# In the three sum passes of a graph network, one gathered tile in 64 is fetched row by row from SyncE

## The chip, the cores and the metric

The kernel runs on one core of one Trainium2 chip. The metric is the device time of one execution in microseconds (us). Three runs of the kernel before took 6132.98, 6137.14 and 6137.98 us; the median is 6137.14 us.

## The reference, cut to what matters

A network of four graph layers runs over 6250 nodes with 128 features and 106,250 directed edges, which come sorted by destination. Each layer adds its result to x. Layers 0 and 3 are attention layers with 4 heads (a softmax over the edges that enter a node). Layers 1 and 2 are sums; their core is

```python
# layer 1, twice (8 edge types); h: 6250 x 128
xt  = einsum('nd,rde->rne', h, W)                    # a table: one row per (node, type)
agg = segment_sum(xt[edge_type_8, src], dst, 6250)   # 106,250 rows fetched and summed
h   = relu(agg + h @ SW + b)
# layer 2, once (2 edge types)
msg = where(edge_type_2 == 0, h[src] @ Wd.T + bd, h[src] @ Wc.T + bc)
out = relu(segment_sum(msg, dst, 6250) + h @ Ws.T + bs)
```

So there are three sums in all. In each, for every edge, one row of 128 floats (512 bytes) is fetched from a table by a number that is src times the count of types, plus the type, and rows with one destination are added.

## The kernel before, in words

The program is a chain of stages with a barrier of all engines between them: `setup`, then five times `dense` (a product that writes a table to DRAM) followed by a pass over the edges, then `finish`. Passes 0 and 4 are attention passes (`gat_pass`), passes 1, 2 and 3 are sum passes (`sum_pass`). Only the sum passes are changed, with a little of `setup`.

The edges are padded to 832 tiles of 128 edges. A tile has one edge on each of the 128 partitions. `rows` (SBUF) has 64 slots for tiles; a pass makes 13 rounds (`ROUNDS`) of 64 tiles. A round has 8 batches (`BATCHES`) of 8 tiles (`BT`) and 16 quads of 4 tiles (`QT`).

In a sum pass each engine walks the rounds in its own loop, and semaphores set the order:

- GpSimd (`gather`, L607 to L620) waits for a batch until its indices are in (`idx_in[k]`) and until TensorE has used the same slots in the round before (`multiplied`). Then it issues 8 indirect DMAs (L617), one for each tile; each takes 128 indices from `idx_slot` and fetches 128 rows. Each DMA adds 16 to `rows_in[k]`.
- SyncE (L661 to L665) waits in each round, batch by batch, until the batch's rows are in (`rows_there`) and then issues `feed` (L604), one DMA that brings the next round's 8 columns of indices into `idx_slot`.
- TensorE (L670 to L682) waits for `rows_there` ahead of every second quad. A quad is 4 products of a tile's rows by a 0/1 matrix `s_mat` that VectorE has built from the destinations (L636); the last one adds 1 to `multiplied`.
- VectorE (L684 to L694) builds `s_mat` and adds each product into `acc`, at a column that it reads from `base_row` into registers (L642, four values a quad).

`setup` has SyncE load the edge arrays (`edge_loads`, L181) and then the weights (`loads`, L183), in program order on one queue, and 16 small attention columns (L188). VectorE makes the index arrays there: `idx_rel` = 8·src + type (L238), `idx_typ` = 2·src + type (L240). A barrier ends it after the products of L281 and L282, which wait for the last small columns.

Of the kernel before, what the change touches and what calls it, by code (L numbers as in the profile page):

```python
# [26 lines left out]
P = 128  # L27
N = 6250
E = 106250
D = 128  # L30
H = 4
R = 8
KT = 2
# [3 lines left out]
NP = NB * P  # L37
# [3 lines left out]
BT = 8  # L41
SLOTS = 2 * GT
NT = 832
NQ = NT // 4
ROUNDS = NT // SLOTS
BATCHES = SLOTS // BT
QT = 4
SLOT_QUADS = SLOTS // QT
NO_NODE = 1 << 14
AP = 3 * H  # L50
BIG = 1.0e38
# [7 lines left out]
i32 = mybir.dt.int32  # L59
ALU = mybir.AluOpType  # L60
# [3 lines left out]
def build(nc, a, out):  # L64

    ctx = ExitStack()
    with ctx:
        def sb(name, shape, dt=f32):
            return ctx.enter_context(nc.sbuf_tensor(name, shape, dt))

        def sem(name):
            return ctx.enter_context(nc.semaphore(name))
# [3 lines left out]
        def settle(engine):  # L76

            engine.sem_inc(settled, 1)
# [3 lines left out]
        tab_rel1 = nc.dram_tensor("tab_rel1", (NP * R, D), f32).ap()  # L82
        tab_rel2 = nc.dram_tensor("tab_rel2", (NP * R, D), f32).ap()
        tab_typ = nc.dram_tensor("tab_typ", (NP * KT, D), f32).ap()
# [2 lines left out]

        x_nm = sb("x_nm", [P, NB, D])
        acc = sb("acc", [P, NP])
        den = sb("den", [H, NP])  # L90
        rows = sb("rows", [P, SLOTS, W0])
        idx_slot = sb("idx_slot", [P, SLOTS], i32)
        idx_src = sb("idx_src", [P, NT], i32)
        idx_rel = sb("idx_rel", [P, NT], i32)
        idx_typ = sb("idx_typ", [P, NT], i32)
        dst_rel = sb("dst_rel", [P, NT])
# [27 lines left out]
        flat = ps[:, :, :].rearrange("p b c -> p (b c)")  # L124


        def setup():
            sx = ExitStack()
            with sx:
                def tmp(name, shape, dt=f32):  # L130
                    return sx.enter_context(nc.sbuf_tensor(name, shape, dt))
# [5 lines left out]
                part_hf = tmp("part_hf", [P, 1])  # L137
                first = tmp("first", [P, P])
                dst_i = tmp("dst_i", [P, NT], i32)
                dst_f = tmp("dst_f", [P, NT])  # L140
                rel_i = tmp("rel_i", [P, NT], i32)
                typ_i = tmp("typ_i", [P, NT], i32)
                base_f = tmp("base_f", [P, NT])
                base_i = tmp("base_i", [P, NT], i32)
                last_i = tmp("last_i", [1, NT + 1], i32)
                first_i = tmp("first_i", [1, NT + 1], i32)
                att0 = tmp("att0", [P, 2 * H])
                att3 = tmp("att3", [H * C3, 2 * H])
                w0t = tmp("w0t", [P, D])
# [2 lines left out]
                loaded_att, pool_done, made, link, folded = (sem("loaded_att"), sem("pool_done"), sem("made"),  # L152
                                                             sem("dve_link"), sem("folded"))
# [2 lines left out]
                    (rel_i[:, :], a["edge_type_8"]), (typ_i[:, :], a["edge_type_2"]),  # L156
                    (first_i[:, :], a["dst_row"][:, 1:1 + (NT + 1) * P].rearrange("o (t e) -> o t e", e=P)[:, :, 0]),
                    (last_i[:, :], a["dst_row"][:, 0:(NT + 1) * P].rearrange("o (t e) -> o t e", e=P)[:, :, 0]),
                ]
                loads = [  # L160
                    (x_nm[:, :, :], a["x"].rearrange("(b p) f -> p b f", p=P)),
# [14 lines left out]
                with nc.Block() as block:  # L176
# [32 lines left out]
                    def _(dve):  # L209
# [16 lines left out]
                        for own, shift in ((own_head0, 5), (own_head3, 4)):  # L226
# [12 lines left out]
                                                       ALU.mult, ALU.add)  # L239
                        nc.vector.scalar_tensor_tensor(idx_typ[:, :], idx_src[:, :], float(KT), typ_i[:, :],  # L240
                                                       ALU.mult, ALU.add)
                        nc.vector.tensor_tensor(carry_row[:, :], last_i[:, 0:NT], last_i[:, 1:NT + 1], ALU.not_equal)
                        nc.vector.tensor_tensor(same_row[:, :], first_i[:, 0:NT], first_i[:, 1:NT + 1],
                                                ALU.not_equal)
                        nc.vector.tensor_scalar(base_row[:, :], first_i[:, 0:NT], float(N), None, ALU.min)
                        nc.vector.tensor_copy(dst_f[:, :], dst_i[:, :]).then_inc(made, 1)
                        dve.wait_ge(made, 1)
                        nc.vector.tensor_scalar(carry_row[:, :], carry_row[:, :], -BIG, None, ALU.mult)
                        nc.vector.tensor_scalar(same_row[:, :], same_row[:, :], -BIG, None, ALU.mult)
# [2 lines left out]
                        dve.wait_ge(made, 2)  # L252
                        nc.vector.tensor_scalar(block_row[:, :], block_row[:, :], float(AP), None, ALU.mult)
                        dve.wait_ge(folded, 1)
                        nc.vector.tensor_scalar(base_f[:, :], flat[:, 0:NT], float(N), None,
                                                ALU.min).then_inc(link, 1)
                        dve.wait_ge(link, done + 1)
                        nc.vector.tensor_tensor(dst_rel[:, :], dst_f[:, :], base_f[:, :], ALU.subtract)
                        nc.vector.tensor_copy(base_i[:, :], base_f[:, :]).then_inc(link, 1)
                        dve.wait_ge(link, done + 2)  # L260
                        nc.vector.tensor_scalar(base_i[:, :], base_i[:, :], 7, None, ALU.logical_shift_right)
                        nc.vector.tensor_scalar(dst_i[:, :], dst_i[:, :], 7, None,
# [332 lines left out]
        s_mat = sb("s_mat", [P, 2, QT, P])  # L595
        idx_in = [sem(f"idx_in{k}") for k in range(BATCHES)]
        rows_in = [sem(f"rows_in{k}") for k in range(BATCHES)]
        multiplied = sem("multiplied")
        added = sem("added")
        s_ready = sem("s_ready")  # L600

        def feed(sp, index, q, k):

            sp.dma_start(idx_slot[:, k * BT:(k + 1) * BT],  # L604
                         index[:, bass.ds(q * SLOTS + k * BT, BT)]).then_inc(idx_in[k], 16)

        def gather(pool, n, table, width, used, before):  # L607


            with pool.Fori(0, ROUNDS) as q:  # L610
                for k in range(BATCHES):
                    pool.wait_ge(idx_in[k], (n * ROUNDS + 1) * 16 + q * 16)
                    settle(pool)
                    pool.wait_ge(used, before + q * SLOT_QUADS + (k + 1) * (BT // QT))
                    settle(pool)
                    for j in range(k * BT, (k + 1) * BT):
                        nc.gpsimd.indirect_dma_start(  # L617
                            out=rows[:, j, 0:width], out_offset=None, in_=table[:, :],
                            in_offset=bass.IndirectOffsetOnAxis(ap=idx_slot[:, j:j + 1], axis=0),
                        ).then_inc(rows_in[k], 16)  # L620

        def rows_there(engine, n, q, k):

            engine.wait_ge(rows_in[k], (n * ROUNDS + 1) * 16 * BT + q * 16 * BT)

        def credits(n, pe, dve):

# [25 lines left out]
                dve.wait_ge(added, n * NT + 2 * QT + g * QT + k)  # L653
                add(k, firsts[k]).then_inc(added, 1)

        def sum_pass(n, table, index):

            with nc.Block() as block:
                @block.sync
                def _(sp):  # L660
                    with sp.Fori(0, ROUNDS - 1) as q:  # L661
                        for k in range(BATCHES):
                            rows_there(sp, n, q, k)
                            feed(sp, index, q + 1, k)

                @block.gpsimd
                def _(pool):
                    gather(pool, n, table, D, multiplied, n * NQ)

                @block.tensor  # L670
                def _(pe):
                    with pe.Fori(0, ROUNDS) as q:
                        for j in range(SLOT_QUADS):
                            g = q * SLOT_QUADS + j
                            if j % (BT // QT) == 0:
                                rows_there(pe, n, q, j // (BT // QT))
                            pe.wait_ge(s_ready, n * NQ + g + 1)
                            pe.wait_ge(added, n * NT + (g + 1) * QT)
                            for k in range(QT):
                                last = nc.tensor.matmul(ps[:, j % 2, k * P:(k + 1) * P], rows[:, j * QT + k, 0:D],  # L680
                                                        s_mat[:, j % 2, k, :], start=True, stop=True)
                            last.then_inc(multiplied, 1)  # L682

                @block.vector  # L684
                def _(dve):
                    with dve.Fori(0, ROUNDS) as q:
                        for j in range(-1, SLOT_QUADS):
                            if j + 1 < SLOT_QUADS:
                                build_s(dve, n, q * SLOT_QUADS + j + 1, (j + 1) % 2).then_inc(s_ready, 1)
                            if j >= 0:  # L690
                                def add(k, first):
                                    at = acc[:, bass.ds(first, P)]
                                    return nc.vector.tensor_tensor(at, at, ps[:, j % 2, k * P:(k + 1) * P], ALU.add)  # L693
                                add_quad(dve, n, q * SLOT_QUADS + j, add)  # L694
# [546 lines left out]
        dense(0, "x", wx0, W0, tab_gat0, idx_src, heads=H)  # L1241
        gat_pass(0, 0, tab_gat0, W0, C0, own_head0)
        dense(1, "gat", w_rel[0], R * D, tab_rel1, idx_rel, loop=w_loop[0], loop_bias=bias_loop[0])
        sum_pass(1, tab_rel1, idx_rel)
        dense(2, "inner", w_rel[1], R * D, tab_rel2, idx_rel, loop=w_loop[1], loop_bias=bias_loop[1])
        sum_pass(2, tab_rel2, idx_rel)
        dense(3, "sum", w_typ, KT * D, tab_typ, idx_typ, row_bias=bias_typ, loop=w_self, loop_bias=bias_self)
        sum_pass(3, tab_typ, idx_typ)
        dense(4, "sum", wx3, W3, tab_gat3, idx_src, heads=H, clear=True)
        gat_pass(4, 1, tab_gat3, W3, C3, own_head3)  # L1250
        finish()
# [40 lines left out]
```

## Time and profile before

| What | us |
|---|---|
| median of three runs (6132.98 to 6137.98) | 6137.14 |
| span of the profiled execution, first to last instruction | 6125.8 |
| GpSimd busy | 4153.3 (68%) |
| TensorE products / VectorE busy | 2884.1 / 2884.3 (47% each) |
| ScalarE busy | 806.2 (13%) |

A run's time holds more than its span: 11.3 us between the span and the median here. GpSimd's busy time is that of its indirect DMAs: 4160 of them, 832 in each of five passes. The span is a chain of stages, so a share of the whole span says little. The sum passes lie between 1421 and 2495, 2609 and 3683, and 3775 and 4846 us from the start of the span, the attention passes in 90 to 1250 and 4905 to 6060 us, and the products that write the tables between them. The granted TensorE clock was 0.643 of full speed over the span.

### The profile page before, as it was taken

Reading aid. Unit: us, or ns where it says so; the run is one execution under the profiler, and the core shown is the slowest. Engines: PE = TensorE matmul, PEld = TensorE weight load, DVE = VectorE, ACT = ScalarE, POOL = GpSimd, SP = SyncE. Lnnn points to the kernel's source line nnn. Section 1 sums busy time; section 2 is a strip of 40 time slices with the busy share of each in tenths; the row PEclk is TensorE's granted clock in tenths of the full one; section 3 lists DMA queues with packets and bytes.
Section 4 is the critical chain, followed back from the end, with each engine's and each line's share of the span. In section 5 each row is a group of like instructions: output and inputs, shape, how many; then the busy total and the mean of one; then the engine's idle time right before and its main releaser. Section 6 shows DMA issues by size and latency. Waiting matters only on the chain. (4 is left out here: it accounts for less than half of the span.)

```text
span 6125.8 us, 75709 instructions
## 1 busy us (share of the span) xinstructions
PE 2884.1 (47%) x15390; PEld 2348.7 (38%) x15391; DVE 2884.3 (47%) x9271; ACT 806.2 (13%) x1888; POOL 4153.3 (68%) x4170
## 2 busy tenths in 40 slices
PE   4566666674333333733333335333333545545456
PEld 2444444443333333433333334333333434444445
DVE  4676767763333333333333334333333445656556
ACT  3222222131000000300000002000000222222220
POOL 3777777605777777177777772777777477777772
PEclk7787777786565666855566557655566656665665
DMA  3222222222222222422222222222222111111111
GB/s 90 54 52 54 53 53 53 46 116 95 52 51 52 52 51 52 180 53 51 52 52 51 52 51 61 52 54 52 52 52 52 41 29 29 29 29 28 29 28 32
DMA packets 267823, 331.85 MB, mean 54 GB/s; under 512 B 156267, under 2 KB 186091, under 8 KB 267563
## 3 DMA queue, kind: packets, MB, share of 16 engines
q0 software_dynamic: 133120, 249.04, 17.9%
q1 hardware_dynamic: 134458, 80.64, 4.3%
q14 instruction: 224, 1.83, 0.1%
q8 instruction: 21, 0.34, 0.0%
HBM read 259.44 MB, written 67.79 MB: 53 GB/s over the span
## 5 line engine op out<-in xcount | busy, mean ns | idle before, releaser
L617 POOL DMA_INDIRECT rows<-tab_rel,idx_slot x1664 | 1620.7, 974 | 845.7 <-issue 839.0
L617 POOL DMA_INDIRECT rows<-tab_gat,idx_slot x1664 | 1717.0, 1032 | 663.5 <-issue 640.3
L680 PE MATMUL ps<-s_mat,rows 128*128 128x128 f32 x4992 | 1149.0, 423 | 2084.8 <-DMA rows<-tab_rel,idx_slot 1391.1
L680 PEld LDWEIGHTS ps<-s_mat,rows 128*128 128x128 f32 x4992 | 1070.7, 326 | 2162.8 <-issue 2162.8
L693 DVE TENSOR_TENSOR acc<-acc,ps 128x128 f32 x2496 | 721.1, 289 | 2069.9 <-PE ps L680 1790.6
L617 POOL DMA_INDIRECT rows<-tab_typ,idx_slot x832 | 807.5, 971 | 355.5 <-issue 351.8
L1035 PE MATMUL ps<-s_mat,g_weighted 128*128 128x128 f32 x3328 | 684.2, 369 | 171.8 <-DVE s_mat L636 171.2
L636 DVE TENSOR_TENSOR s_mat<-iota,dst_rel 128x512 f32<-128x512 f32 x1040 | 710.1, 686 | 64.3 <-issue 43.1
L1035 PEld LDWEIGHTS ps<-s_mat,g_weighted 128*128 128x128 f32 x3328 | 589.5, 266 | 244.0 <-issue 208.0
L1008 DVE TENSOR_TENSOR acc<-acc,ps 128x128 f32 x1664 | 476.8, 287 | 123.2 <-PE ps L1039 22.5
L953 ACT ACTIVATE g_dist<-ps,neg_p 128x512 f32<-128x512 f32 x416 | 285.9, 687 | 1526.0 <-PE ps L898 1502.0
L382 ACT ACTIVATE p_y<-acc 128x128 f32 (+1 forms) x100 | 24.4, 301 | 2158.3 <-PEq L568 2158.3
L833 DVE TENSOR_TENSOR g_z<-g_ad_s,rows 128x128 f32<-128x128 f32 x52 | 15.2, 292 | 587.4 <-DMA rows<-tab_gat,idx_slot 587.4
L1039 PE MATMUL ps<-s_mat,g_e_e 128*4 128x128 f32 x1664 | 272.6, 320 | 0.0
L922 PE MATMUL ps<-ident,g_logit 128*128 128x128 f32 x52 | 24.7, 475 | 518.1 <-DVE g_logit L836 518.1
L957 ACT ACTIVATE g_s_t<-g_dist 128x512 bf16<-128x512 f32 x416 | 262.1, 630 | 13.4
L898 PE MATMUL ps<-g_mod_b,pick 128*128 128x128 bf16 x1664 | 205.7, 263 | 104.1 <-DVE g_mod_b L783 97.6
L985 DVE TENSOR_TENSOR g_weighted<-rows,g_e_e 128x512 f32<-128x512 f32 (+1 forms) x416 | 227.5, 547 | 4.3 <-ACT g_scale L973 4.3
L1012 DVE TENSOR_TENSOR den<-den,ps 4x128 f32 x832 | 223.3, 268 | 3.2 <-issue 3.2
L922 PEld LDWEIGHTS ps<-ident,g_logit 128*128 128x128 f32 x52 | 9.5, 182 | 529.8 <-DVE g_logit L836 529.8
L503 PE MATMUL ps<-w_rel,p_hid_t 128*128 128x512 f32 x400 | 192.6, 605 | 8.1 <-ACT p_hid_t L396 8.1
L914 PE MATMUL ps<-ad_nm,g_s_t 128*128 x1664 | 147.6, 186 | 85.3 <-DVE g_ad_e L816 75.1
(154 smaller groups left out, 2370.9 us busy)
## 6 DMA issues: line engine op xcount, KB each, us to landing
tab_rel<-p_stage SPq DMA_DIRECT2D x100, 512.0 KB
rows<-tab_gat,idx_slot POOLq DMA_INDIRECT x1664
rows<-tab_rel,idx_slot POOLq DMA_INDIRECT x1664
rows<-tab_typ,idx_slot POOLq DMA_INDIRECT x832
tab_typ<-p_stage SPq DMA_DIRECT2D x50, 128.0 KB
g_dtm_i<-in_dst_row SPq DMA_DIRECT2D x52, 65.0 KB, 2.3
idx_slot<-idx_src SPq DMA_DIRECT2D x208, 4.0 KB, 1.7
idx_slot<-idx_rel SPq DMA_DIRECT2D x208, 4.0 KB, 1.7
```

The source lines that it names most:

```text
L617: nc.gpsimd.indirect_dma_start(out=rows[:, j, 0:width], out_offset=None, in_=table[:, :], in_offset=bass.IndirectOffsetOnAxis(ap=idx_slot[ ...
L636: return nc.vector.tensor_tensor(s_mat[:, slot, :, :], iota[:, :].unsqueeze(1).to_broadcast([P, QT, P]), dst_rel[:, bass.ds(g * QT, QT)].u ...
L680: last = nc.tensor.matmul(ps[:, j % 2, k * P:(k + 1) * P], rows[:, j * QT + k, 0:D], s_mat[:, j % 2, k, :], start=True, stop=True)
L693: return nc.vector.tensor_tensor(at, at, ps[:, j % 2, k * P:(k + 1) * P], ALU.add)
L898: last = nc.tensor.matmul(bc_ps[:, t * P:(t + 1) * P], pick[:, k * QT + t, :], mod_b[:, :], start=True, stop=True)
L953: nc.scalar.activation(dist[:, :], bc_ps, ACT.Abs, bias=neg_p[:, 0:1]).then_inc(c["dist_ready"], 1)
L957: nc.scalar.activation(s_t[:, k % 2, :], dist[:, :], ACT.Relu, bias=1.0, scale=-1.0).then_inc(c["st_ready"], 1)
L985: nc.vector.tensor_tensor(weighted[:, j % 2, :, 0:HC].rearrange("p t (h c) -> p t h c", h=H), rows[:, tiles, 0:HC].rearrange("p t (h c) -> ...
L1008: return nc.vector.tensor_tensor(at, at, ps[:, j % 2, k * P:(k + 1) * P], ALU.add)
L1012: return nc.vector.tensor_tensor(at, at, ps[0:H, 2 + j % 2, k * P:(k + 1) * P], ALU.add)
L1035: last = nc.tensor.matmul(ps[:, j % 2, k * P:(k + 1) * P], weighted[:, j % 2, k, :], s_mat[:, j % 2, k, :], start=True, stop=True)
L1039: last = nc.tensor.matmul(ps[0:H, 2 + j % 2, k * P:(k + 1) * P], e_e[:, b, j * QT + k, :], s_mat[:, j % 2, k, :], start=True, stop=True)
```

## The change

In passes 1, 2 and 3 the tile in slot 63 (the last of each round) is no longer gathered by GpSimd. SyncE loads that tile's 128 row numbers, 8 at a time, from SBUF into registers and issues for each of them one DMA that copies one row of 512 bytes from the table to its partition of the slot, 16 rows ahead of each of its eight waits of a round. A new semaphore `rows_sp` counts them; TensorE waits for it ahead of quad 15. SyncE begins a round's rows when `multiplied` tells that the round before has been used up. GpSimd makes 63 gathers a round, 7 in the last batch.

```diff
+SP_SLOT = SLOTS - 1
+SP_BATCH = BATCHES - 1
+SP_STEP = P // BATCHES
+SP_LOAD = 8
...
+                    (row_src[:, :, :], by_slot(a["src_row"])), (row_t8[:, :, :], by_slot(a["edge_type_8_row"])),
+                    (row_t2[:, :, :], by_slot(a["edge_type_2_row"])),
...
+                        nc.vector.scalar_tensor_tensor(row_rel[:, :, :], row_src[:, :, :], float(R), row_t8[:, :, :],
+                                                       ALU.mult, ALU.add)
+                        nc.vector.scalar_tensor_tensor(row_typ[:, :, :], row_src[:, :, :], float(KT), row_t2[:, :, :],
+                                                       ALU.mult, ALU.add)
...
                     for j in range(k * BT, (k + 1) * BT):
+                        if j in by_sp:
+                            continue
                         nc.gpsimd.indirect_dma_start(
...
+        def per_round(n, k):
+            return BT - 1 if k == SP_BATCH and n in (1, 2, 3) else BT
...
+        def sp_rows(sp, n, q, table, index_row, k):
+            if k == 0:
+                sp.wait_ge(multiplied, n * NQ + SLOT_QUADS + q * SLOT_QUADS)
+            for lo in range(k * SP_STEP, (k + 1) * SP_STEP, SP_LOAD):
+                _, at = nc.values_load_multi_w_load_instructions(
+                    index_row[0:1, bass.ds(q, 1), lo:lo + SP_LOAD].rearrange("o q e -> o (q e)"),
+                    engines=(mybir.EngineType.SP,), min_val=0, max_val=table.shape[0] - 1,
...
+                for e in range(SP_LOAD):
+                    sp.dma_start(rows[lo + e:lo + e + 1, SP_SLOT, 0:D], table[bass.ds(at[e], 1), :]).then_inc(rows_sp, 16)
+        def sp_rows_there(engine, n, q):
+            engine.wait_ge(rows_sp, ((n - 1) * ROUNDS + 1) * 16 * P + q * (16 * P))
...
                     with sp.Fori(0, ROUNDS - 1) as q:
                         for k in range(BATCHES):
+                            sp_rows(sp, n, q, table, index_row, k)
                             rows_there(sp, n, q, k)
                             feed(sp, index, q + 1, k)
+                    for k in range(BATCHES):
+                        sp_rows(sp, n, ROUNDS - 1, table, index_row, k)
...
                             if j % (BT // QT) == 0:
                                 rows_there(pe, n, q, j // (BT // QT))
+                            if j == SP_SLOT // QT:
+                                sp_rows_there(pe, n, q)
```

`setup` also loads the row numbers' parts onto partition 64 (three DMAs of 13 x 128 numbers, ahead of the weights in SyncE's queue), and VectorE makes `row_rel` and `row_typ` from them. To find room, `den` becomes partitions 0 to 3 of a tile `low_rows` whose partition 64 holds the two, and four scratch arrays of `setup` move into `rows`, which is not yet in use.

## Rows read from the trace of the kernel before

**Rows 1.** The page's costliest groups: line, operation, count, busy, mean ns, idle before.
```profile
L617 POOL DMA_INDIRECT rows<-tab_rel,idx_slot x1664 | 1620.7, 974 | 845.7 <-issue 839.0
```

**Rows 2.** Busy time by stretch, the first sum pass.
```profile
1421.00:2492.00 1071.00, 383.14 (x1662) 357.15 (x1663) 366.66 (x1035) 0.00 (x0) 810.39 (x832) 0.58 0.21 51
```

**Rows 3.** Line 617 in each sum pass: duration ns min/median/max, first and last start.
```profile
L617 POOL DMA_INDIRECT rows<-tab_rel,idx_slot x832: 940/944/1465, 1422.0 to 2484.7; - x167
...
L617 POOL DMA_INDIRECT rows<-tab_rel,idx_slot x832: 940/944/1465, 2609.9 to 3672.5; - x167
...
L617 POOL DMA_INDIRECT rows<-tab_typ,idx_slot x832: 940/944/1465, 3775.7 to 4835.5; - x167
```

**Rows 4.** Who waited for whom: us in total, times, longest.
```profile
PE ps L680 <- DMA rows<-tab_rel,idx_slot: 1391.1, 208, 20.7
```

**Rows 5.** The same for SyncE's queue.
```profile
SPq L604 <- DMA rows<-tab_rel,idx_slot: 1846.8, 192, 12.7
```

**Rows 6.** Order of time, first sum pass's start: start, us, what, idle before.
```profile
1431.15 0.94 POOL L617 DMA_INDIRECT rows<-tab_rel,idx_slot  x1 [0.30 <-issue]
1432.39 0.95 POOL L617 DMA_INDIRECT rows<-tab_rel,idx_slot  x1 [0.30 <-issue]
...
1433.97 3.78 PE L680 MATMUL ps<-s_mat,rows 128*128 128x128 f32 x16 [20.70 <-DMA rows<-tab_rel,idx_slot]
```

**Rows 7.** The same at that pass's end.
```profile
2484.67 0.94 POOL L617 DMA_INDIRECT rows<-tab_rel,idx_slot  x1 [0.30 <-issue]
2488.87 3.78 PE L680 MATMUL ps<-s_mat,rows 128*128 128x128 f32 x16 [8.31 <-DMA rows<-tab_rel,idx_slot]
```

**Rows 8.** Line 587, register-addressed table writes: duration ns min/median/max.
```profile
L587 SPq FUSED_REGOPS  x250: 37/37/57, 49.7 to 4902.0; - x125
...
L587 SPq MOVE tab_rel<-p_stage x100: 29/29/38, 1287.3 to 2602.6; - x100
L587 SPq DMA_DIRECT2D tab_rel<-p_stage x100: 332/332/361, 1287.4 to 2602.7; - x100
```

**Rows 9.** Lines 580, 300 and 296, SyncE's other DMAs from DRAM to SBUF.
```profile
L580 SPq DMA_DIRECT2D p_primer<-in_L_gnn_bias x5: 228/244/253, 42.9 to 44.1; - x5
...
L300 SPq DMA_DIRECT2D den<-inv_rows x2: 265/272/278, 1262.2 to 6068.4; - x2
...
L296 SPq DMA_DIRECT2D folded_den<-den_rows x2: 339/340/341, 1256.8 to 6063.1; - x2
```

**Rows 10.** SyncE in order of time: the last of 16 small columns.
```profile
38.95 0.42 SPq L188 DMA_DIRECT2D att<-in_L_gnn_att_src  x1
39.41 0.42 SPq L188 DMA_DIRECT2D att<-in_L_gnn_att_dst  x1
```

**Rows 11.** Line 604, the feeds.
```profile
L604 SPq FUSED_REGOPS  x480: 46/46/77, 102.4 to 5933.0; - x160
...
L604 SPq DMA_DIRECT2D idx_slot<-idx_rel x208: 485/486/604, 1415.0 to 3593.2; - x104
...
DMA to landing us min/median/max: 1.7/1.7/3.5
```

**Rows 12.** Lines 642 and 907: four registers loaded from SBUF.
```profile
L642 DVEq TENSOR_LOAD <-base_row x1040: 339/344/604, 143.3 to 6056.7; - x174
...
L907 PEldq TENSOR_LOAD <-block_row x416: 327/332/521, 94.1 to 5997.2; - x139
```

**Rows 13.** The setup in order of time.
```profile
10.27 11.47 SPq L183 DMA_DIRECT2D wx<-in_L_gnn_W  x1
...
16.88 1.02 DVE L238 SCALAR_TENSOR_TENSOR idx_rel<-idx_src,rel_i 128x832 int32<-128x832 int32 x1
...
41.31 0.56 PE L281 MATMUL ps<-att,w0t 128*128 128x8 f32 x2 [16.42 <-DMA att<-in_L_gnn_att_dst]
```

**Rows 14.** The page's DMA queues: packets, MB, share of 16 engines.
```profile
q1 hardware_dynamic: 134458, 80.64, 4.3%
```

More of the change, by code:

```diff
@@ L48 @@
 SLOT_QUADS = SLOTS // QT
+SP_SLOT = SLOTS - 1
+SP_BATCH = BATCHES - 1
+SP_STEP = P // BATCHES
+SP_LOAD = 8
+SIDE = 64
 NO_NODE = 1 << 14
@@ L89, in build @@
         acc = sb("acc", [P, NP])
-        den = sb("den", [H, NP])
+        low_rows = sb("low_rows", [P, NP])
+        den = low_rows[0:H, :]
+        row_rel, row_typ = (low_rows[SIDE:SIDE + 1, m * ROUNDS * P:(m + 1) * ROUNDS * P].bitcast(i32)
+                            .rearrange("o (q e) -> o q e", e=P) for m in range(2))
         rows = sb("rows", [P, SLOTS, W0])
@@ L139, in setup @@
                 dst_i = tmp("dst_i", [P, NT], i32)
-                dst_f = tmp("dst_f", [P, NT])
                 rel_i = tmp("rel_i", [P, NT], i32)
                 typ_i = tmp("typ_i", [P, NT], i32)
-                base_f = tmp("base_f", [P, NT])
                 base_i = tmp("base_i", [P, NT], i32)
@@ L146, in setup @@
                 first_i = tmp("first_i", [1, NT + 1], i32)
+                by_slot = lambda t: t.rearrange("o (q s e) -> o q s e", s=SLOTS, e=P)[:, :, SP_SLOT, :]
+                spare = rows[:, :, :].rearrange("p s w -> p (s w)")
+                dst_f, base_f = spare[:, 0:NT], spare[:, NT:2 * NT]
+                row_src, row_t8, row_t2 = (
+                    spare[SIDE:SIDE + 1, 2 * NT + m * ROUNDS * P:2 * NT + (m + 1) * ROUNDS * P].bitcast(i32)
+                    .rearrange("o (q e) -> o q e", e=P) for m in range(3))
                 att0 = tmp("att0", [P, 2 * H])
@@ L245, in _ @@
                         nc.vector.tensor_scalar(base_row[:, :], first_i[:, 0:NT], float(N), None, ALU.min)
-                        nc.vector.tensor_copy(dst_f[:, :], dst_i[:, :]).then_inc(made, 1)
+                        nc.vector.tensor_copy(dst_f, dst_i[:, :]).then_inc(made, 1)
                         dve.wait_ge(made, 1)
@@ L254, in _ @@
                         dve.wait_ge(folded, 1)
-                        nc.vector.tensor_scalar(base_f[:, :], flat[:, 0:NT], float(N), None,
+                        nc.vector.tensor_scalar(base_f, flat[:, 0:NT], float(N), None,
                                                 ALU.min).then_inc(link, 1)
                         dve.wait_ge(link, done + 1)
-                        nc.vector.tensor_tensor(dst_rel[:, :], dst_f[:, :], base_f[:, :], ALU.subtract)
-                        nc.vector.tensor_copy(base_i[:, :], base_f[:, :]).then_inc(link, 1)
+                        nc.vector.tensor_tensor(dst_rel[:, :], dst_f, base_f, ALU.subtract)
+                        nc.vector.tensor_copy(base_i[:, :], base_f).then_inc(link, 1)
                         dve.wait_ge(link, done + 2)
@@ L597, in build @@
         rows_in = [sem(f"rows_in{k}") for k in range(BATCHES)]
+        rows_sp = sem("rows_sp")
         multiplied = sem("multiplied")
@@ L605, in feed, with gather @@
                          index[:, bass.ds(q * SLOTS + k * BT, BT)]).then_inc(idx_in[k], 16)
-        def gather(pool, n, table, width, used, before):
+        def gather(pool, n, table, width, used, before, by_sp=()):
             with pool.Fori(0, ROUNDS) as q:
@@ L620, in gather @@
                         ).then_inc(rows_in[k], 16)
+        def per_round(n, k):
+            return BT - 1 if k == SP_BATCH and n in (1, 2, 3) else BT
         def rows_there(engine, n, q, k):
-            engine.wait_ge(rows_in[k], (n * ROUNDS + 1) * 16 * BT + q * 16 * BT)
+            earlier = sum(per_round(m, k) for m in range(n)) * ROUNDS
+            engine.wait_ge(rows_in[k], (earlier + per_round(n, k)) * 16 + q * (16 * per_round(n, k)))
+        def sp_rows(sp, n, q, table, index_row, k):
[5 more added lines that the diff above has]
+                    engines=(mybir.EngineType.SP,), min_val=0, max_val=table.shape[0] - 1,
+                    skip_runtime_bounds_check_because="a node's number and an edge's type, both bounded by the inputs")
+                for e in range(SP_LOAD):
+                    sp.dma_start(rows[lo + e:lo + e + 1, SP_SLOT, 0:D], table[bass.ds(at[e], 1), :]).then_inc(rows_sp, 16)
+        def sp_rows_there(engine, n, q):
+            engine.wait_ge(rows_sp, ((n - 1) * ROUNDS + 1) * 16 * P + q * (16 * P))
         def credits(n, pe, dve):
@@ L654, in add_quad, with sum_pass @@
                 add(k, firsts[k]).then_inc(added, 1)
-        def sum_pass(n, table, index):
+        def sum_pass(n, table, index, index_row):
             with nc.Block() as block:
@@ L662, in _ @@
                         for k in range(BATCHES):
+                            sp_rows(sp, n, q, table, index_row, k)
                             rows_there(sp, n, q, k)
                             feed(sp, index, q + 1, k)
+                    for k in range(BATCHES):
+                        sp_rows(sp, n, ROUNDS - 1, table, index_row, k)
                 @block.gpsimd
                 def _(pool):
-                    gather(pool, n, table, D, multiplied, n * NQ)
+                    gather(pool, n, table, D, multiplied, n * NQ, (SP_SLOT,))
                 @block.tensor
@@ L1243, in build @@
         dense(1, "gat", w_rel[0], R * D, tab_rel1, idx_rel, loop=w_loop[0], loop_bias=bias_loop[0])
-        sum_pass(1, tab_rel1, idx_rel)
+        sum_pass(1, tab_rel1, idx_rel, row_rel)
         dense(2, "inner", w_rel[1], R * D, tab_rel2, idx_rel, loop=w_loop[1], loop_bias=bias_loop[1])
-        sum_pass(2, tab_rel2, idx_rel)
+        sum_pass(2, tab_rel2, idx_rel, row_rel)
         dense(3, "sum", w_typ, KT * D, tab_typ, idx_typ, row_bias=bias_typ, loop=w_self, loop_bias=bias_self)
-        sum_pass(3, tab_typ, idx_typ)
+        sum_pass(3, tab_typ, idx_typ, row_typ)
         dense(4, "sum", wx3, W3, tab_gat3, idx_src, heads=H, clear=True)
@@ L1267 @@
         arrays[name] = edges(host[name], fill)
+    for name in ("src", "edge_type_2", "edge_type_8"):
+        arrays[name + "_row"] = np.concatenate([host[name], np.zeros(NT * P - E, host[name].dtype)]).reshape(1, -1)
     ends = np.full((1, (NT + 1) * P + 2), NO_NODE, host["dst"].dtype)
```

## The prediction, as put on record before the change was run

> **What bounds the kernel now.** I read the page's costliest groups first. GpSimd's gathers lead, and their idle time is put down to "issue", so the engine itself is the pace [rows 1]. The reader should next see by stretch where that holds: in the first sum pass GpSimd is busy 810 of 1071 us, TensorE and VectorE 383 and 367 [rows 2] (the other two passes read alike). The list of waits says who follows whom: TensorE waits 208 times for gathered rows, 6.7 us each, twice for each of the 104 batches of a pass [rows 4]. In order of time the gathers start every 1.25 us, 0.94 busy and 0.30 between [rows 6].
>
> So a sum pass lasts as long as its 832 gathers. Over a whole pass a gather costs (2484.7 - 1422.0)/831 = 1.279 us, in the third pass 1.275 [rows 3]; mean 1.278. A round of 64 is 81.8 us. SyncE meanwhile stands in waits: 1846.8 us in 192 waits, 9.6 us of every batch's 10.2 [rows 5].
>
> **What is removed.** One gather in 64, 13 x 3 = 39 in all: 39 x 1.278 = 49.8 us. Nothing else of GpSimd's changes, so this is the most that can be gained. A round of 63 is 80.5 us. The gain is paid out only while SyncE's 128 rows of a round come in less time than that.
>
> **What a row costs SyncE.** The trace has no one-row DMA with a register address. Each needs a register computation, a move (both stand in front of the register-addressed table writes, 37 and 29 ns [rows 8]) and the DMA's issue. Between two of SyncE's instructions lie 0.04 us: the small columns start 0.46 apart and take 0.42 [rows 10]. For the issue the bounds are far apart. A DMA of one number into one partition takes 0.244, one into four partitions 0.272, one into 128 partitions 0.340 [rows 9]; columns issued back to back take 0.42 [rows 10]. I take 0.34: it is the middle, equals the whole-tile load from a DRAM table, and is next to the 0.332 of the only register-addressed table DMAs [rows 8, 9]. A row is then 0.077 + 0.069 + 0.38 = 0.526 us, within 0.43 to 0.61.
>
> The Trainium skill ("DMA: Bandwidth & Descriptors", on why a DMA increments its semaphore by 16) says that software can cut a contiguous one-dimensional copy into a multiple of 16 so that it runs on up to 16 engines, where a single number runs on one. By it the one-partition price of 0.244 is not this row's, and the 16-engine prices of 0.34 to 0.42 are; no run here shows a 512-byte row.
>
> **SyncE's round, added up.**
> - Rows: 128 x 0.526 = 67.3 us.
> - Register loads: 16 of eight values. Four values take 0.344 on VectorE, 0.332 on TensorE [rows 12]. Eight cost between the same (all latency) and twice that, 0.33 to 0.69; I take 0.43, nearer to latency since the rows hardly differ. With an address computation and two gaps 0.556; 16 of them 8.9 us.
> - Feeds: 0.046 + 0.486 + two gaps = 0.61 [rows 11]; seven lie on the path, 4.3 us, the eighth behind the last row's landing.
> - The turn of the round: SyncE may start the next only when TensorE has used the slot. A small transfer lands 1.7 us after its issue begins [rows 11], 1.3 after it ends; the last quad is half of 3.78 us for a batch [rows 6], 1.9; signals 0.3 (an estimate). 3.5 us.
> - Sum: 84.0 us, against 80.5 for the gathers and 81.8 before.
>
> SyncE becomes the bound, by little. For one batch: 16 rows and two loads are 9.5 us in a wait of 9.6.
>
> **A pass.** In the first round SyncE keeps step (9.5 + 0.6 against 10.2 a batch). Batch 6 is in at 55 x 1.278 + 2.8 = 73.1 (2.8 from its last gather's start to TensorE's start [rows 6]); then a feed, 9.5 us of rows, 1.3 and 2.2 to the end of the last quad: 86.7. Eleven rounds of 84.0 follow, and a last one without feeds, 79.7: 1090.4 us. Before, from first gather to last quad: 2488.87 + 3.78 - 1421.97 = 1070.7 [rows 6, 7]. That is 19.7 a pass, 59 for three.
>
> **What else moves.**
> - The SyncE wait for `multiplied`: queued behind it are the round's rows and feeds. GpSimd needs a feed only a round after the batch that SyncE waited for, so 10 us of lateness is hidden behind 80 us; while SyncE leads the pace GpSimd waits for used slots and not for indices.
> - TensorE's wait ahead of quad 15: behind it are the next round's quads. Those are in SBUF by then and TensorE is busy 383 of 1071 us [rows 2], so it catches up.
> - DMA engines: at 4.3% of 16 engines' span for 134458 packets [rows 14] a packet takes 31 ns. Were every row 16 packets, a round would have 2048, or 4 us on each of 16 engines in 84 us, beside a DMA share of 0.21 [rows 2]. Hidden; without that cover each batch would land under 1 us later, which a pace of issue does not show.
> - Setup: three more DMAs of 0.4 to 0.5 us stand in SyncE's queue ahead of the weights, and the products that end the stage wait for the last DMA in that queue [rows 13]. The stall of 11.47 us there may swallow them; 0 to 2 us, I take 1.5. VectorE's two products of 1664 numbers take twice 1.02 each, 4.1 us, hidden behind TensorE's wait of 16.4 us for the same DMAs [rows 13].
>
> Sum on the profiled execution: 6125.8 + 59 + 1.5 = 6186 us of span. Adding the 11.3 us by which the median run exceeds this span gives **6198 us**, 1.0% slower.
>
> **Rivals.**
> - *SyncE keeps pace, the gathers stay the bound.* It needs a pass's 12 turning rounds below 81.0 us, a row below (81.0 - 16.7)/128 = 0.502 us, an issue below 0.316. For it: one- and four-partition DMAs took 0.244 and 0.272 [rows 9]. Against it: the register-addressed DMAs took 0.332 [rows 8]. At 0.244 SyncE needs 0.43 x 128 + 16.7 = 71.7 us, its last rows land 1 us after batch 7, which nobody needs for a round, and the whole 49.8 is gained: 6137.1 - 49.8 + 1.5 = **6089 us**. The sign turns at a row of 0.513, an issue of 0.327.
> - *The issue backs up.* Small transfers from DRAM issued in a run took 0.42 [rows 10]. If a row does too, it is 0.606 and the round 94.3; a pass is 13 x 94.3 - 4.3 = 1221.6, 151 more than before, and the time 6137 + 453 + 1.5 = **6592 us**. Against it: there nothing stands between two DMAs, here 0.15 us of register work, and the run of columns starts one every 0.46 us, more often than my rows.
> - *Register loads at twice four values*: 0.69 instead of 0.43, 4.2 us a round, 12 x 3 x 4.2 = 150 more: **6349 us**. The trace's loads differ by 17 ns at most in their minimum and median between engines [rows 12], which speaks for a fixed latency.
>
> The Trainium skill (same page, its table of latencies) puts a floor of about 600 ns under a register load. The trace's medians of 0.344 and 0.332 [rows 12] lie below it and decide here; by the page the loads would add 16 x 0.17 = 2.7 us a round, 98 us in all.
>
> **How the numbers follow.** SyncE sets the pace by a little: 0.50, and its own range is 6130 to 6300 (20 ns on a row are 12.3 x 3 x 2.6 = 95 us); of this 0.07 is within 0.2%, about what a measurement of this kernel can tell from no change (12 us). The gathers stay the bound: 0.30, all faster. The issue backs up: 0.14. Dear register loads: 0.06. So faster 0.30, same 0.07, slower 0.63. The range goes from 6080, under the first rival, to 6500, which leaves out the backed-up issue and little else.
>
> **What would show it.** SyncE's one-row DMAs with a median near 0.34 and starts 0.53 apart. GpSimd waiting at each batch 7 for TensorE, some 3 us a round, with its round at 84 us instead of 81.8. TensorE's longest wait ahead of quad 15, for SyncE's rows. Register loads near 0.43. If instead GpSimd's gathers follow each other at 1.25 us through the turn of every round, with rounds of 80.5 us, the row was cheaper than 0.50 us and the first rival holds; with row starts at 0.6 us, the second.

## The result and the profile after

The changed kernel takes 6094.61 us (median of four, 6089.32 to 6103.45) against 6135.06 us. The ratio is 0.994, with a 95% interval of 0.9926 to 0.9954: it is faster by 28 to 45 us. The forecast was 6198 us, slower by 1.0%, because SyncE would set the pace of the sum passes. It does not. GpSimd's gathers still do, and what came is the first rival of the prediction, with 40 us of its gain of 48.

First the page's costliest groups of the kernel after (columns as in [rows 1]; the second row is the third sum pass):

```profile
L638 POOL DMA_INDIRECT rows<-tab_rel,idx_slot x1638 | 1603.0, 979 | 837.5 <-issue 828.0
...
L638 POOL DMA_INDIRECT rows<-tab_typ,idx_slot x819 | 806.1, 984 | 349.6 <-issue 342.9
```

There are 39 gathers fewer and the idle time is still "issue": nobody keeps GpSimd waiting. But the mean of a gather rose from 974 to 979 ns against [rows 1]. The gathers by pass (columns as in [rows 3]):

```profile
L638 POOL DMA_INDIRECT rows<-tab_rel,idx_slot x819: 940/944/1453, 1416.4 to 2467.9; - x164
...
L638 POOL DMA_INDIRECT rows<-tab_rel,idx_slot x819: 940/944/1463, 2593.7 to 3641.1; - x164
...
L638 POOL DMA_INDIRECT rows<-tab_typ,idx_slot x819: 940/944/1466, 3742.8 to 4796.8; - x164
```

From first to last start the passes take 1051.5, 1047.4 and 1054.0 us; [rows 3] give 1062.7, 1062.6 and 1059.8. That is 32.2 us of the 38.3 by which the span fell (6125.8 to 6087.5). The rest is in stages that were not changed, where executions differ by as much.

Now the step on which the forecast stood, SyncE's row (line 662: register computation, move, DMA; duration ns min/median/max) and its load of eight registers (line 657):

```profile
L662 SPq FUSED_REGOPS  x4992: 37/37/47, 1416.4 to 4788.7; - x200
L662 SPq DMA_DIRECT2D rows<-tab_rel x3328: 224/225/339, 1416.5 to 3632.9; - x196
...
L657 SPq TENSOR_LOAD <-low_rows x624: 690/712/925, 1415.6 to 4785.0; - x156
```

The issue of a row takes 0.225 us, where 0.34 was forecast; register work is as in [rows 8] (a move is 29 ns here too). The starts of neighbouring rows lie 0.409 us apart, 0.424 on average. A load takes 0.71 where 0.43 was forecast.

SyncE in order of time, a batch of a round and the next one's rows (start, us, what; the rows are merged, with the batch's second load among them):

```profile
1502.32 7.32 SPq L662 DMA_DIRECT2D rows<-tab_rel  x16
1509.88 0.54 SPq L623 DMA_DIRECT2D idx_slot<-idx_rel  x1
1511.61 7.31 SPq L662 DMA_DIRECT2D rows<-tab_rel  x16
```

A batch starts every 9.3 us here, against 10.2 of the gathers. SyncE's waits show what is left of its idle time (us in total, times, longest):

```profile
SPq L623 <- DMA rows<-tab_rel,idx_slot: 102.4, 108, 4.2
SPq L623 <- DMA rows<-tab_typ,idx_slot: 55.3, 53, 4.2
```

157.7 us in 39 rounds, 4 us of a round of 81.0, where it had been 9.6 us a batch [rows 5]. SyncE keeps pace, but narrowly. The queue's packets tell how a row travels (columns as in [rows 14]):

```profile
q1 hardware_dynamic: 144520, 83.23, 4.5%
```

10,062 more than before for 4992 rows: two packets a row, one of 512 bytes and one of 4 in the trace (the other 78 are of the three new DMAs in `setup`). It went as one piece and was not cut.

### The profile page after: what moved, and what is told of

Its sections match the earlier page's. It is cut to its first block and busy times, and to the rows that moved or that the text cites. A ratio compares the mean times of both kernels' runs of the same rounds, so it can differ in the third digit from the quotient of the medians.

```text
span 6087.5 us, 92014 instructions
## 1 busy us (share of the span) xinstructions
PE 2907.5 (48%) x15390; PEld 2365.7 (39%) x15391; DVE 2885.5 (47%) x9273; ACT 806.1 (13%) x1888; POOL 4128.0 (68%) x4131
## 5 line engine op out<-in xcount | busy, mean ns | idle before, releaser
L638 POOL DMA_INDIRECT rows<-tab_rel,idx_slot x1638 | 1603.0, 979 | 837.5 <-issue 828.0
L727 PE MATMUL ps<-s_mat,rows 128*128 128x128 f32 x4992 | 1166.3, 428 | 2035.3 <-DMA rows<-tab_rel,idx_slot 1269.9
L1004 ACT ACTIVATE g_s_t<-g_dist 128x512 bf16<-128x512 f32 x416 | 262.0, 630 | 13.1
L1059 DVE TENSOR_TENSOR low_rows<-low_rows,ps 4x128 f32 x832 | 224.2, 269 | 6.7 <-issue 6.7
L961 PEld LDWEIGHTS ps<-ad_nm,g_s_t 128*128 128x128 bf16 x1664 | 119.2, 108 | 166.6 <-issue 152.6
```

Of the source, the lines that this page charges most:

```text
L638: nc.gpsimd.indirect_dma_start(out=rows[:, j, 0:width], out_offset=None, in_=table[:, :], in_offset=bass.IndirectOffsetOnAxis(ap=idx_slot[ ...
L1004: nc.scalar.activation(s_t[:, k % 2, :], dist[:, :], ACT.Relu, bias=1.0, scale=-1.0).then_inc(c["st_ready"], 1)
L1059: return nc.vector.tensor_tensor(at, at, ps[0:H, 2 + j % 2, k * P:(k + 1) * P], ALU.add)
```

## The experiments

Each edit is to the changed kernel unless said otherwise. Ratios are to the kernel before on the same chip, whose medians were 6121.2 (experiments 1, 2, 5, 6) and 6128.4 us (3, 4, 7, 8); beside 9 to 12 it ran once, in 6113.5 us. "Long" gathers are counted in one trace of each kernel.

The theory (A) after the changed kernel's run: a row is cheap since it is one piece, so the gathers stay the bound; and the missing part of the gain is lost in gathers that start while VectorE builds `s_mat`. Such gathers, long ones of over 1.1 us, number 150 in the three passes before and 204 after.

**1. No rows at all.**

```diff
-                            sp_rows(sp, n, q, table, index_row, k)
...
-                            if j == SP_SLOT // QT:
-                                sp_rows_there(pe, n, q)
```

> The changed kernel without SyncE's row DMAs and register loads and without TensorE's wait for them: slot 63 keeps old rows, so one tile in 64 is wrong. GpSimd makes 63 gathers a round. In the changed kernel's trace 204 gathers of the sum passes last about 1.4 us (150 before); each of them starts while VectorE builds s_mat. Theory A (the part of the gain that is missing is lost to those meetings, which depend on the phase of the two engines alone): the phase is as in the changed kernel, some 180 to 225 long gathers, 6095 us within 10. Rival B (SyncE's 128 DMAs a round slow the gathers): the full 49 us come out, 6086 us, with about 148 long gathers.

Measured: 6090.8 us, 0.9946 (0.9934 to 0.9959), the changed kernel's ratio within the interval, and 190 long gathers. Its costliest groups:

```profile
L638 POOL DMA_INDIRECT rows<-tab_rel,idx_slot x1638 | 1599.5, 976 | 836.9 <-issue 827.2
...
L638 POOL DMA_INDIRECT rows<-tab_typ,idx_slot x819 | 805.3, 983 | 354.2 <-issue 347.1
```

The gathers are as long without SyncE's 4992 DMAs (976 and 983 ns) as with them (979 and 984). Rival B falls: without the rows no more of the gain comes out.

**2. The rows beside 64 gathers.**

```diff
-            return BT - 1 if k == SP_BATCH and n in (1, 2, 3) else BT
+            return BT
...
-                    gather(pool, n, table, D, multiplied, n * NQ, (SP_SLOT,))
+                    gather(pool, n, table, D, multiplied, n * NQ)
...
-                    sp.dma_start(rows[lo + e:lo + e + 1, SP_SLOT, 0:D], ...
+                    sp.dma_start(low_rows[lo + e:lo + e + 1, 4000:4000 + D], ...
```

> All 64 tiles gathered by GpSimd as before, and SyncE's 128 row DMAs and register loads made as well, into 128 columns of low_rows that nobody reads; TensorE waits for them at quad 15. Theory A: SyncE's round takes some 70 us of 81.8 and hides; 125 to 175 long gathers, 6135 us within 10. Rival B: the DMAs slow the gathers, 200 or more long ones, 6150 us or more.

Measured: 6126.4 us, 1.0014 (1.0005 to 1.0022), 171 long gathers. SyncE's work hides behind 64 gathers but for some 9 us (3 to 13); in the trace the gathers' time above 944 ns is 5 us more than before, with 21 more long ones. A's numbers hold, B's don't.

**3 and 4. The build reads iota from PSUM**, in the kernel before and in the changed one.

```diff
+                    cols = ps[:, 7, 0:P]
+                    nc.vector.tensor_copy(cols, iota[:, :]).then_inc(iota_moved, 1)
+                    dve.wait_ge(iota_moved, n)
...
-            return nc.vector.tensor_tensor(s_mat[:, slot, :, :], iota[:, :].unsqueeze(1)...
+            return nc.vector.tensor_tensor(s_mat[:, slot, :, :], cols.unsqueeze(1)...
```

> The kernel before with one edit: in the sum passes VectorE builds s_mat from a copy of iota in PSUM (bank 7, copied once a pass), so that the build reads one operand from SBUF instead of two. In the kernel before 150 of 2496 gathers of the sum passes last about 1.4 us instead of 0.94, and each starts while a build runs. Theory A (GpSimd's gather waits for a build that reads two operands from SBUF): no long gathers; 832 x 1.249 + 8 = 1047 us a pass, 71 us less in all, 0.988 of before. Rival E (any build, or TensorE's and the DMAs' work at that moment, does it): some 150 long gathers, 1.000 of before.

> The changed kernel with the same edit. Theory A: no long gathers; the round of 63 gathers is 63 x 1.249 = 78.7 us, above SyncE's shortest round (66.2 us of rows and loads, some 6.3 of feeds, 4.8 of the turn: 77.3), so the gathers stay the bound, barely: 819 x 1.249 + 8 = 1031 us a pass, 118 us less than before in all, 0.981 of before; it beats the changed kernel by 80 us. Rival E: 0.994, as the changed kernel.

Measured: 6049.3 us, 0.987 (0.9855 to 0.9885), for the kernel before with the edit; 6001.5 us, 0.9793 (0.9779 to 0.9806), for the changed kernel with it. No gather of their sum passes is long. The changed kernel without the edit shows the meeting in order of time:

```profile
1523.92 0.69 DVE L678 TENSOR_TENSOR s_mat<-iota,dst_rel 128x512 f32<-128x512 f32 x1
1524.01 1.42 POOL L638 DMA_INDIRECT rows<-tab_rel,idx_slot  x1 [0.30 <-issue]
```

The gather starts 0.09 us into a build and takes 1.42. The same in experiment 3:

```profile
1496.77 0.68 DVE L637 TENSOR_TENSOR s_mat<-ps,dst_rel 128x512 f32<-128x512 f32 x1
1496.85 0.94 POOL L618 DMA_INDIRECT rows<-tab_rel,idx_slot  x1 [0.30 <-issue]
```

The build lasts as long, and the gather that starts 0.08 us into it takes 0.94. Of 233 gathers that start during a build in experiment 3 none is long; before, 150 of 229 were. Those 150 end 0.81 to 0.82 us after the build that they met, wherever in it they started, so they wait for its end. Another 36 started in a build's first 0.04 us, took at most 0.95 and went ahead of it: those builds took 0.72 to 0.76 us instead of 0.68. So it is not the build, nor what else happens then, but the operand that it reads from SBUF. That was rival E's ground, and it falls. The passes of experiment 4 (line 639):

```profile
L639 POOL DMA_INDIRECT rows<-tab_rel,idx_slot x1638: 940/944/961, 1422.3 to 3589.8; - x182
L639 POOL DMA_INDIRECT rows<-tab_typ,idx_slot x819: 940/944/961, 3692.9 to 4714.1; - x164
```

The maximum of a gather fell from 1466 to 961 ns. A pass takes 1021.2 us here and 1037.3 in experiment 3: 16.1 less, three times 48.3 us. That is the whole price of 39 gathers at 1.249 us, 48.7. Once the gathers' length no longer depends on where they meet the build, the change yields all that it takes away. Experiment 4 beats both kernels.

**5. A row as 16 pieces**, which is the price that I had feared.

```diff
+                    parts = lambda t: t.rearrange("o (a c) -> o a c", a=16)[:, :, 0:7]
+                    sp.dma_start(parts(rows[lo + e:lo + e + 1, SP_SLOT, 0:D]),
+                                 parts(table[bass.ds(at[e], 1), :])).then_inc(rows_sp, 16)
```

> The changed kernel, each row moved as 16 pieces of 7 numbers (the last of every eight is left out, so the output differs) instead of one piece of 128. Theory A (a row was cheap since it is one piece): issue 0.34 to 0.42 us, a row 0.52 to 0.60, SyncE's round 88 to 98 us against 80.5 for 63 gathers; it sets the pace, as the prediction had it: 6350 to 6700 us, GpSimd waiting at the last batch of each round. Rival C (the price of an issue does not hang on the number of pieces): 0.225 us, 6095 us.

Measured: 7155.9 us, 1.169 (1.1673 to 1.1707). The issue, and who waits:

```profile
L663 SPq DMA_DIRECT2D rows<-tab_rel x3328: 506/506/1293, 1418.4 to 4358.1; - x196
...
PE ps L729 <- DMA rows<-tab_rel: 1654.8, 26, 71.5
```

The mechanism of the forecast is there: TensorE waits once a round, 64 us of it, for SyncE's rows, and a round takes 109.3 us. The size is off again, now upward: 0.506 us instead of 0.34 to 0.42.

**6. A quarter more rows.**

```diff
+            again = [(k * SP_STEP, True)] if k % 2 else []
+            for lo, extra in [(lo, False) for lo in range(...)] + again:
...
+                    there = low_rows[lo + e:lo + e + 1, 4000:4000 + D] if extra else rows[...]
```

> The changed kernel with 32 more row DMAs and 4 more register loads a round (into columns of low_rows that nobody reads), in batches 1, 3, 5 and 7. With the changed kernel's 0.408 us a row and 0.84 a load SyncE's round is 160 x 0.408 + 20 x 0.84 + 4.3 + 3.5 = 89.9 us. Theory A (the prediction's model of the pace was right and only the price of a row was off): it is over 80.5, so SyncE sets the pace, 12 x 89.9 - 988 = 91 us a pass more than before, 6400 us within 60. Rival D (SyncE does not set the pace even then, its lateness is taken up by the 64 slots): 6095 us.

Measured: 6570.7 us, 1.0734 (1.0718 to 1.0749). SyncE sets the pace, as the model says, and rival D falls; the time is some 110 us above A's range all the same. A round takes 93.8 us, not 89.9: a row costs 0.423 on average, a feed 0.8 and not 0.61, and the turn, from the end of the last row's issue to the next round's first load, 3.6 (the load's price held). 160 x 0.423 + 20 x 0.84 + 7 x 0.8 + 3.6 = 93.7. GpSimd in one stretch of it (the releaser of its idle time in brackets):

```profile
1989.63 0.94 POOL L638 DMA_INDIRECT rows<-tab_rel,idx_slot  x1 [4.79 <-PE ps L729]
...
2037.10 0.94 POOL L638 DMA_INDIRECT rows<-tab_rel,idx_slot  x1 [2.78 <-DMA idx_slot<-idx_rel]
```

It waits for used slots, and also for the index feeds that stand behind SyncE's rows. The prediction had only the first of these waits.

**7. A row as 4 pieces** (of 31 numbers: `a=4`, `0:31`).

> The changed kernel, each row moved as 4 pieces of 31 numbers (the last of every 32 is left out, so the output differs). Measured so far: issue 0.225 us as one piece, 0.506 as 16. Theory A (each piece adds 0.019): 0.28 us, a row 0.465, SyncE's round 77.3 + 128 x 0.056 = 84.5 us; with the measured pass of 13 rounds (13 C - 2) 1096 us, 26 more than before: 1.013 of before, slower by the mechanism that the prediction named. Rival F (a step at more than one piece): 0.5 us and 1.16 of before. Rival C: 0.225 and 0.994.

Measured: 7782.6 us, 1.2704 (1.2685 to 1.2724). All three theories missed: four pieces cost 0.577 us, more than sixteen. F's step at more than one piece is there, but larger.

**8. Four registers a load** (`SP_LOAD = 4`).

> The changed kernel with four registers a load instead of eight (32 loads a round instead of 16). A load of eight took 0.71 us. Theory G (a load costs 0.09 a value): 0.35 us a load, 32 x 0.49 = 15.7 us a round against 13.6; SyncE's round 79.4, still under the gathers' 80.5; the time as the changed kernel's, within 15 us. Rival H (a load waits for the row DMAs issued just before it, whatever its size): 0.6 us or more, 24 us a round, SyncE's round 88: 150 us slower than the kernel before.

Measured, one run: 6176.6 us.

```profile
L657 SPq TENSOR_LOAD <-low_rows x1248: 463/470/720, 1419.3 to 4887.9; - x179
```

Between G and H: 0.47 us for four, 0.71 for eight. That would be 0.23 and 0.06 a value, but the same load of eight takes 0.527 in experiments 5 and 9 and 0.92 to 0.93 in 7, 10 and 12, where only the form of the rows differs. So a part of a load hangs on the DMAs ahead of it, and no price by the value is shown. SyncE's round comes to 83.9 us and now sets the pace: the first pass ends 1082.3 us after its first gather, 12 more than the 1070.7 before. This is the forecast's case, a round a little over that of the gathers, and it costs what the forecast's model says: 12 x 83.9 - 988 is 19 more a pass, 12 to 28 were measured.

**9 to 12. What makes a row's issue dear.** The forms of 16 pieces of 4 numbers, 4 of 16, 1 of 31 and 2 of 32 (`a` and the slice as in 5).

> The changed kernel, each row moved as 16 pieces of 4 numbers, every eighth number on (half of the row is left out). Measured: issue 0.225 us as one piece of 512 bytes, 0.506 as 16 of 28 bytes, 0.577 as 4 of 124. Theory P (what counts is whether a row is one piece or several): issue 0.5 us or more, SyncE's round near 109 us, some 7150 us. Theory Q (28 and 124 bytes are dear since they are odd sizes; several even pieces cost what I had forecast): 16 bytes, issue 0.34 to 0.42, SyncE's round 91 to 101 us, 6480 to 6880 us.

> The changed kernel, each row moved as 4 pieces of 16 numbers (half of the row is left out). Theory P: issue 0.5 us or more, as the 0.577 of 4 pieces of 124 bytes; 7100 to 7780 us. Theory Q: 64 bytes, issue 0.28 to 0.34 us, SyncE's round 84 to 92 us, 6200 to 6500 us.

> The changed kernel, only the first 31 numbers of each row fetched, as one piece of 124 bytes (the rest of the row is left out). Theory P: issue 0.225 us, the time of the changed kernel, 6090 us within 15. Theory Q: above 0.4 us, 6700 us or more.

> The changed kernel, each row moved as 2 pieces of 32 numbers (half of the row is left out). Theory P: issue 0.5 us or more, 7100 us or more. Theory Q: 128 bytes, issue 0.24 to 0.30 us, SyncE's round 79 to 87 us, 6090 to 6320 us.

One run each: 7158.4, 7787.1, 6078.4 and 7709.0 us. The issue in experiment 9 is 0.506 us, as in 5; those of 10, 11 and 12, in that order:

```profile
L663 SPq DMA_DIRECT2D rows<-tab_rel x3328: 576/577/1411, 1423.9 to 4781.6; - x196
```

```profile
L662 SPq DMA_DIRECT2D rows<-tab_rel x3328: 224/225/339, 1422.2 to 3628.5; - x196
```

```profile
L663 SPq DMA_DIRECT2D rows<-tab_rel x3328: 562/568/788, 1414.2 to 4727.6; - x196
```

Theory P holds in all four (the time of experiment 10 is 7 us above its range), Q in none: one piece costs 0.225 us whether it has 124 or 512 bytes; two, four or sixteen pieces cost 0.51 to 0.58, whatever their size. Why sixteen are cheaper than four stays open, and so does why the whole-tile loads of [rows 9], with 128 rows, were at 0.34.

## Why the prediction was wrong

**The step that failed is the issue of a row.** The prediction put it at 0.34 us, "the middle" of bounds from 0.244 to 0.42, and "next to the 0.332 of the only register-addressed table DMAs". It measured 0.225, just under the lower bound, the one-partition row of [rows 9]. A row was 0.424 us on average instead of 0.526: 128 x 0.102 = 13.1 us less a round. Nothing else had to change for the first rival to hold: 128 x 0.424 + 16.7 = 71.0, far under 80.5. That 6094.6 lies between 6080 and 6500 is owed to that rival, which the lower end took in; of the rounds of 84 us and of GpSimd's wait at each batch 7 nothing came. I went by the kind of address where the shape decides: one piece or several (experiments 5, 7, 9 to 12). A register's address cost nothing that shows beyond the 37 and 29 ns that were counted: 0.225 with one, 0.228 at the least without [rows 9].

The page that I weighed there ("DMA: Bandwidth & Descriptors" of the Trainium skill, on why a DMA increments its semaphore by 16) allows that software cuts a contiguous copy. It was not done to this one: two packets a row. So the sentence spoke for a price that this row did not have.

**Loads and feeds were too low, and that hid how close it was.** A load of eight took 0.71 us and not 0.43. A latency of 0.344 for four values on VectorE [rows 12] was read as nearly fixed; on SyncE a load moves with its size and with the rows ahead of it (experiment 8). With what goes with it a load cost 0.84 instead of 0.556, 4.5 us a round: the price of the dear rival, without its time, as the round stayed below that of the gathers. Feeds came to 0.8 (1.3 us a round). SyncE's shortest round is 128 x 0.424 + 16 x 0.84 + 7 x 0.8 + 3.6 = 76.9 us; the trace after has 81.0 less 4.0 of waits. With these prices the sign would have turned at an issue of (82.4 - 13.4 - 5.6 - 3.6)/128 - 0.199 = 0.268 us instead of 0.327. The margin was 0.04 us on each row.

**The turn's 3.5 us were right by luck.** It measured 3.6 (experiments 6 and 8; the 0.3 for signals in it no run shows by itself). It was forecast as a wait for TensorE, which in experiment 6 ended last in 17 of its 36 turns at most, 11.8 us in all. The other part is SyncE's own: the eighth feed, and 2.4 us from its loop's branch back to the next instruction, which waits for no semaphore. That way back took 0.12 us before and in experiment 1, so it came with the rows in the loop; the prediction had no term for it.

**The rest of the rounds' model held.** The pace where SyncE leads, 12 turning rounds and a first and last of their own, gives experiment 6, with its measured round, as 6121 + 3 x (12 x 93.8 - 988) = 6534 us; 6571 were measured. TensorE's wait ahead of quad 15 and GpSimd's idle time at the last batch show there as described, though the wait for feeds had been argued away. (The 208 waits of [rows 4] are those of two passes, one for each batch.)

**The most that can be gained was priced by a mean that does not hold.** "39 x 1.278 = 49.8" takes the gathers' average, 1.249 us and a share of meetings with the build. The change takes gathers at 1.249 away, 48.7 us, and can shift the rest against VectorE's builds: the long ones numbered 150 in the trace before and 204 after. The time above 944 ns a gather was 30 x 1664 + 27 x 832 = 72 us before and 35 x 1638 + 40 x 819 = 90 us after. So in these two executions 18 of the 48.7 went into longer gathers, and 31 were left (32.2 measured in the passes). Before, the third pass, which [rows 1] lacks, was

```profile
L617 POOL DMA_INDIRECT rows<-tab_typ,idx_slot x832 | 807.5, 971 | 355.5 <-issue 351.8
```

Experiment 1 has a like loss without a row fetched (190 long ones), experiments 3 and 4 have neither loss nor long gathers. The medians say the same without a count: the change gained 40, 30 and 35 us with both operands in SBUF (the result; experiment 1; experiment 11, one run each) and 48 with one in PSUM (experiment 4 against 3). How much is lost differs between executions: experiment 11, with the same gathers as the changed kernel, has 164 long ones, and its three passes are 47 us shorter than in the trace before. That the phase of two engines sets their number is argued from these counts and not shown.

**Hidden parts.** The DMA engines' share stayed at 0.21 in the passes, and two packets a row are an eighth of the 16 that the bound had allowed. The setup's 1.5 us were not lost: the last small column starts at 39.24 us, before at 39.41 [rows 10]; the stall of 11.47 us in [rows 13] took the three new DMAs in and fell to 9.25. VectorE's two products took 1.88 us each and hid, as forecast.

**What lies around the span** is 1.8 us in the profiled run after (6089.32 against 6087.5), not the 11.3 that the forecast added. The profile of before was of an execution faster than the three that were shown.

## What to carry to other kernels

Where the price of a new DMA form decides, look for the row of the same shape (pieces, partitions) and not of the same addressing, and work out at which price the sign turns: here 0.27 us lay between the two candidates. When one engine's instructions fill a stage back to back, look at the spread of their durations too; 150 of 2496 gathers at 1.4 instead of 0.94 us were worth more (79 us, experiment 3) than the gathers that the change took away. An engine that is handed work in its waiting time should be measured in its shortest round: 77.0 of 81.0 us holds, four registers a load instead of eight do not.

## What the runs showed of the hardware

- A gather that starts more than 0.04 us into a build in which VectorE compares two operands from SBUF ends no sooner than 0.8 us after it, and takes up to 1.47 us; one that starts sooner goes first, and the build takes up to 0.76 us instead of 0.68. With one operand in PSUM no gather was delayed (233 cases, at most 0.96 us). The Trainium skill ("SBUF — State Buffer", on who interferes with whom) says that a `tensor_tensor` with both inputs in SBUF contends with GpSimd's reads and that one with at most one SBUF input does not. The traces agree with both halves: 1.42 us against 0.94.
- SyncE issues a register-addressed DMA of one piece every 0.409 us within a batch (median), with 0.225 us for the DMA itself. In two or more pieces the DMA is 0.51 to 0.58.
- A load of registers from SBUF on SyncE took 0.47 us for four values and 0.71 for eight. In experiments 5 and 9, whose row DMAs are in sixteen pieces, the same load of eight took 0.527, and in 7, 10 and 12, with two or four, 0.92 to 0.93; what it waits for is open.
- SyncE's way back to its loop's start took 0.12 us with eight waits and feeds in the loop (before, experiment 1), and 2.4 to 2.6 with 128 rows in it as well (after, experiments 5, 6 and 8). Instruction packets (queue q14) rose from 224 to 467; that they are what it waits for is not shown.
